# Second attention of a gated cross-attention block: score products in two key halves, maxima products between the transposed scores, output weights loaded later

**Profiler page.** The page is one execution under the profiler, slowest core; times in us unless marked ns, Lnnn a source line. Parts: engine busy times, 40 slices in busy tenths (PEclk is TensorE's granted clock), DMA queues, the critical chain, the costliest instruction groups (busy, mean ns, idle before and its releaser), DMA issues. The chain is left out here.

```text
span 988.3 us, 18532 instructions
## 1 busy us (share of the span) xinstructions
PE 948.9 (96%) x6876; PEld 824.1 (83%) x6876; DVE 636.9 (64%) x1102; ACT 479.9 (49%) x937; POOL 358.6 (36%) x255
## 2 busy tenths in 40 slices
PE   4989999999999999999999999999999998999996
PEld 3969988998999899899989988998987886677755
DVE  5577547646765674576567557646754666888856
ACT  4356336534643563365356336534624612665634
POOL 3435316333341443253336317233214721080033
PEclk9999999999999999999999999999999999999999
DMA  6021203200310211032021103300006213933001
GB/s 234 1 49 49 55 1 85 55 9 1 94 53 0 74 25 49 0 85 64 0 60 36 53 0 85 73 12 4 30 15 221 85 43 123 223 73 60 2 1 43
DMA packets 40677, 55.01 MB, mean 56 GB/s; under 512 B 8640, under 2 KB 20544, under 8 KB 40640
## 3 DMA queue, kind: packets, MB, share of 16 engines
q1 hardware_dynamic: 40064, 54.49, 20.4%
q10 hardware_dynamic: 576, 0.00, 0.0%
HBM read 50.22 MB, written 4.26 MB: 55 GB/s over the span
## 5 line engine op out<-in xcount | busy, mean ns | idle before, releaser
L437 DVE TENSOR_TENSOR ptL<-tbank,ptH 128x512 fp32r<-128x512 f32 x192 | 132.3, 689 | 69.4 <-ACT ptH L306 66.8
L306 ACT ACTIVATE ptH<-tbank 128x512 fp32r<-128x512 f32 x192 | 115.7, 603 | 110.5 <-PE tbank L553 110.2
L553 PE MATMUL tbank<-ident,probs 128*128 128x128 f32 x864 | 132.5, 276 | 6.5 <-DVE ptL L437 3.3
L450 DVE TENSOR_REDUCE negmax<-score 128x1 f32<-128x768 f32 x128 | 120.5, 951 | 9.6 <-PE score L80 9.1
L327 ACT ACTIVATE probs<-score,negmax 128x768 f32<-128x768 f32 x128 | 115.7, 904 | 17.4 <-DVE negmax L450 17.3
L78 PE MATMUL obank<-ptH,vH 128*128 128x256 f32 x384 | 121.3, 316 | 0.0
L408 DVE TENSOR_REDUCE sumsq<-probs 128x2 f32<-128x256 f32 (+1 forms) x80 | 42.0, 526 | 114.9 <-ACT probs L301 71.8
L553 PEld LDWEIGHTS tbank<-ident,probs 128*128 128x128 f32 x864 | 97.5, 140 | 17.3 <-DVE ptL L437 10.3
L216 POOL TENSOR_TENSOR rnorm<-sumsq,neg_half 128x2 f32<-128x2 f32 (+1 forms) x80 | 71.4, 896 | 107.3 <-DVE sumsq L410 107.1
L80 PE MATMUL obank<-ptH,vL 128*128 128x256 f32 x384 | 108.8, 283 | 0.0
L80 PE MATMUL score<-wkvH,kvT_lo 128*128 128x256 f32 x384 | 108.7, 283 | 0.0
(11 more groups left out here) (263 smaller groups left out, 2233.7 us busy)
## 6 DMA issues: line engine op xcount, KB each, us to landing
wqo_stage<-in_wq SPq DMA_DIRECT2D x9, 1024.0 KB, 5.8
wqo_stage<-in_wo SPq DMA_DIRECT2D x8, 1024.0 KB, 7.2
factors<-r_scratch SPq DMA_DIRECT2D x32, 256.0 KB, 3.9
wkv_stage<-in_wkv SPq DMA_DIRECT2D x9, 512.0 KB, 6.6
a_qS<-q_scratch SPq DMA_DIRECT2D x24, 128.0 KB, 5.2
ctx_stage<-in_ctxT SPq DMA_DIRECT2D x2, 1024.0 KB, 12.8
kS<-k_scratch SPq DMA_DIRECT2D x32, 64.0 KB, 4.2
q_scratch<-qpart SPq DMA_DIRECT2D x16, 128.0 KB, 1.9
```

The source lines that it names most:

```text
L306: act.activation(out, tbank[c % 2][:], ACT.Copy, scale=scale).then_inc(t_hi, 1)
L437: i = dve.tensor_tensor(out, tbank[c % 2][:], f32(hi), ALU.subtract)
L450: dve.tensor_reduce(negmax[:, m:m + 1], score[m % 2][:, 0:SKV], AX.X, ALU.max, negate=True).then_inc(s_max, 1)
L553: i = pe.transpose(tbank[c % 2][:, n * P:(n + 1) * P], block_in, S.ident[:])
```

**Old kernel.**

- time, median of 3 runs: 989.34 us (989.22 to 989.53)
- the profiled execution: its time: 990.12 us
- the profiled execution: its span: 988.3 us
- TensorE busy in the span: 948.9 us (96%)
- VectorE busy: 636.9 us (64%)
- ScalarE busy: 479.9 us (49%)
- GpSimd busy: 358.6 us (36%)
- score products (L1536): 128, mean 470 ns
- transposed scores (L1549): 256, mean 292 ns
- maxima products (L1562): 512, mean 271 ns
- value products (L1581): 512, mean 385 ns
- stretch 860 to 880 us: TensorE, VectorE, ScalarE busy: 20.00, 16.81, 12.46 us

**Computes.**

```python
q = (query @ Wq).reshape(b, sq, NUM_HEADS, HEAD_DIM).transpose(0, 2, 1, 3)
k = (key @ Wk).reshape(b, sk, NUM_KV_HEADS, HEAD_DIM).transpose(0, 2, 1, 3)
v = (value @ Wv).reshape(b, sk, NUM_KV_HEADS, HEAD_DIM).transpose(0, 2, 1, 3)
k = jnp.repeat(k, rep, axis=1)
v = jnp.repeat(v, rep, axis=1)
scale = HEAD_DIM ** (-0.5)
scores = jnp.einsum('bhqd,bhkd->bhqk', q, k) * scale
probs = jax.nn.softmax(scores, axis=-1)
out = jnp.einsum('bhqk,bhkd->bhqd', probs, v)
out = out.transpose(0, 2, 1, 3).reshape(b, sq, DIM)
return out @ Wo
```

**Modification.** Each score product over 512 keys becomes two of 256, in the order first half of both heads, second half of both heads; only the second half signals VectorE. The blocks of a unit are put in another order. The four loads of the output weights stand behind the operands of the second turn in the queue instead of ahead of all.

```diff
     def sync(sp):
-        wo_v = A.wo1.rearrange("(i s p r) n -> s p r i n", s=2, p=2, r=P // 4)
-        for s in range(2):
-            for pair in range(2):
-                at = 64 * pair + 32 * s
-                sp.dma_start(wo[at:at + 32, :, :], wo_v[s, pair]).then_inc(wo_in, 16)
...
             if i == 1:
+                wo_v = A.wo1.rearrange("(i s p r) n -> s p r i n", s=2, p=2, r=P // 4)
+                for s in range(2):
+                    for pair in range(2):
+                        at = 64 * pair + 32 * s
+                        sp.dma_start(wo[at:at + 32, :, :], wo_v[s, pair]).then_inc(wo_in, 16)
                 ffn.loads(sp)
...
             q = b * SQ + t * P
-            for s, rows in enumerate(half_rows):
-                e = 4 * m + 2 * t + s
-                wait_free("s", e)
-                pe.matmul(score_bank("s", e)[:], qS[rows, i % 2, j, q:q + P], kS[rows, i % 2, b * SC:(b + 1) * SC],
-                          start=True, stop=True).then_inc(pe_s, 1)
+            for part in range(2):
+                for s, rows in enumerate(half_rows):
+                    e = 4 * m + 2 * t + s
+                    if part == 0:
+                        wait_free("s", e)
+                    key = b * SC + part * SC // 2
+                    x = pe.matmul(score_bank("s", e)[:, part * SC // 2:(part + 1) * SC // 2], qS[rows, i % 2, j, q:q + P],
+                                  kS[rows, i % 2, key:key + SC // 2], start=True, stop=True)
+                    if part:
+                        x.then_inc(pe_s, 1)
...
             if m + 1 < NM:
                 scores(m + 1, 0)
-            for h in range(2):
-                scores_T(m, h)
-            for own in (True, False):
-                for h in range(2):
-                    add_maxima(m, h, own)
+            scores_T(m, 0)
+            add_maxima(m, 0, True)
+            scores_T(m, 1)
+            add_maxima(m, 0, False)
+            add_maxima(m, 1, True)
             if m + 1 < NM:
                 scores(m + 1, 1)
+            add_maxima(m, 1, False)
             if m % 2 == 0 and m >= 4:
                 transpose_o((m - 4) // 2)
```

**Predicted.** The prediction took the changed part of the second attention to be bound by TensorE's own work, with no idle time before any block. 989.3 less 2.2 and 0.3 gave 986.8 us, range 983.0 to 990.0.

**Outcome.** Run time stayed within half a per cent, down by 0.35%.

| | before | after |
|---|---|---|
| time, median | 990.59 us (9 runs, 989.22 to 991.47) | 987.03 us (9 runs, 985.15 to 989.63) |
| after over before | | 0.9965, 95% interval 0.9956 to 0.9974 |
| span of the profiled execution | 988.3 us | 985.3 us |
| first score product to first output projection | 831.55 to 942.91: 111.36 us | 831.65 to 939.95: 108.30 us |
| TensorE busy in the span | 948.9 us (96%) | 947.0 us (96%) |

The kernel is 3.5 us faster (0.9965 of 990.59). In the two profiled executions the whole gain lies in the stretch of the second attention, which became 3.06 us shorter; what stands behind it took 45.4 us in both.

A forecast was written before the change was run, and what follows sets the result against it.

The forecast's parts named there:

- ScalarE isn't what TensorE waits for: Second attention, block order: the first exponential can start some 0.3 us earlier, but TensorE does not wait for it; worth nothing.
- The split: Score products of the second attention: two pairs of 256 keys take 0.30 us, 0.03 to 0.04 us less, 2.2 us over 32 units.
- The new order I count as nothing: Order of blocks in a second-attention unit: it removes no product, so it was counted as worth nothing.
- a rival: Second-attention units: loads of maxima products hide under transposed products, 0.16 us a unit or 5 us more; no separate chance given.
- The risk named for the other side: First maxima products stall 0.1 us on their unit's last reduction and added loads show: 4 us lost against 2 gained, 991.5 us.
- The later loads of the output weights: Second turn of the second attention: stack loads go first, worth at most the 0.4 us score products waited on a transfer.

**Why the prediction was right, and where it was wrong.**

The prediction gave 986.8 us, 2.5 us less than before, in a range of 983.0 to 990.0 us. Measured were 987.03 us and a gain of 3.5 us. Direction and time came out, but by luck: the term that carried the sum was worth nothing, and the one set to nothing was the gain. A unit below is the work on two heads and 256 queries, of which the second attention has 32; the settled ones are those from the fifth on.

- **The main cause.** The new order of the blocks took away two waits of TensorE on the engines that use its banks. In the kernel before, every second settled unit held the transposed scores of its second key half 0.13 us until ScalarE's exponential of the unit before had left their bank, and every other unit held a score product 0.08 us until VectorE's reduction had left its bank. With the order alone changed, and 512-key products and loads as before, the kernel took 0.9963 (0.9951 to 0.9975) of the time, 3.7 us less. By the trace of the kernel before, the waits of the settled units sum to 14 x 0.135 = 1.9 us and 13 x 0.08 = 1.0 us, and the first four units, in which score products and transposed scores wait too, became 0.8 us faster (16.65 to 15.87 us from the first score product): 3.7 us, as much as the stretch of the second attention shrank by in a profile of the whole change in which no unit was held up. That the sum comes out so closely is chance: the settled units gained slightly more than these waits, and the last two units with what follows them to the output projection took 0.13 us longer. The wait for the exponential is shown by a run of its own, the next point; that for the reduction is read from the traces alone, where it is present before and absent after.
- **"ScalarE isn't what TensorE waits for" was the step that failed.** It was read from rows in which TensorE showed no idle time before any block. With the exponentials cut to half their columns and the order untouched, eight transposed products took 0.47 us instead of 0.61 us, and eight units 26.35 us instead of 26.93 us. That was a wait. The table of TensorE's idle time can't show one that is shorter than what is still in the pipeline: each product counts about 0.27 us from start to end, and the next ones start 0.12 us apart.
- **The split, forecast at 2.2 us, is worth nothing.** With it alone the kernel took 1.0006 (0.9996 to 1.0016) of the time and the stretch 111.35 us against 111.36 us. The forecast set two different things against each other: the whole time from a score block to the next block, 0.34 us, against the spacing of pairs inside a block of eight, 0.152 us (which held the hidden wait besides; without it the spacing is 0.12 us, and the forecast would have been further off). A block's first pair takes longer than that spacing. With the split alone, the second pair of a score block starts 0.22 us behind the first, whose record starts together with the load of its weights, and the next block 0.12 us behind the second: 0.34 us, as with one pair of 512. The half-array products do run two at a time, as the pairs start some 3 ns apart. The Trainium skill says so for products on different row groups (TensorE: Matmul & The Clock Gate, The mechanism), and the trace agrees. But they did so before the split too, and the split leaves the number of columns as it was.
- **"The new order I count as nothing" had a rival beside it**, in which maxima products between the transposed ones hide their weight loads, worth 5 us. The gain has that place but not that cause: with only the own maxima products of the first half moved between, eight units took 26.33 us, as good as the 26.35 us of the old order with short exponentials. Once the wait is away, hardly anything is left for the placement to hide.
- **The risk named for the other side**, that maxima products moved forward would stall on the last reduction of their unit, came in the first three units only, where their weights load 0.05 us behind the end of that reduction. In all others the load comes 0.28 us or more behind it: the score products came forward too, and the reductions with them.
- **The later loads of the output weights, forecast at 0.3 us,** shortened the stretch by 0.18 us alone, and the time by nothing measurable (0.9997, 0.9988 to 1.0005). The forecast took a row of 0.4 us for a wait on the queries of the second turn. That row is idle time of the weight loader, which is idle 0.41 us at the start of every settled unit, and the unit in question took 3.57 us with and without it, like every second unit. In the new order these loads do matter: with the order alone TensorE stood idle 0.64 us at the second turn, for queries that the faster units reached too early.

Open is 0.15 us in eight units (1.01 us gained by the order alone; 4 x 0.135 and 4 x 0.08 us are 0.86 us), and whether the 0.6 us that the later loads save in the new order shows in the time.

**What to carry to other kernels.**

An engine that a profile calls busy without a gap may still wait in every round: compare the starts of single instructions in equal blocks, and be suspicious where the same block takes 0.61 us in one unit and 0.47 us in the next. When a block is to be replaced by another, compare whole blocks with whole blocks; the spacing inside a long block leaves out what a block's first product costs. Before an idle time in the table of waits is taken for a cost, look whether the same gap stands in every round without that cause. A wait on a bank is cured without any less work by putting something that doesn't need the bank ahead of it, and by issuing earlier what the other engine has to work on.

**What the runs showed of the hardware.**

**A VectorE copy was held for a whole GpSimd instruction.** The profile after has one unit that took 0.81 us longer than its like (units 18 and 16). Its timeline shows where it comes from:

```profile
893.04 1.29 POOL L1163 TENSOR_TENSOR wkvL<-wkv_stage,wkvH 128x512 fp32r<-128x512 f32 x1
893.07 1.47 DVE L1471 COPY a_vcol<-v_rows 128x128 f32<-128x128 f32 x2
895.20 0.29 PEld L1538 LDWEIGHTS a_score<-kS,a_qS 64*128 64x128 f32 x3 [0.66 <-DVE a_negmax L1477]
895.20 0.50 PE L1538 MATMUL a_score<-kS,a_qS 64*128 64x256 f32 x3 [0.46 <-DVE a_negmax L1477]
```

A copy of 128x128 between SBUF tiles takes 0.22 us; the first of these two started 0.03 us behind a GpSimd instruction and took 1.33 us, to 0.08 us behind its end, and the reductions and score products stood behind it. In the second profile of the whole change the pair of copies took 0.67 us, and where GpSimd is quiet it takes 0.35 us. In the run with short exponentials one copy took 0.96 us and in that with the order alone 0.73 us, again to 0.08 us behind the end of a GpSimd instruction: it depends on where GpSimd is at that moment. The stretch was 108.30 us with the longest of these and 107.65 us without. That VectorE and GpSimd have one pair of SBUF ports between them, held by one of the two for a whole instruction, is what the Trainium skill states (SBUF — State Buffer, Who interferes with whom); the trace agrees.

**The clock at the end varies between executions of about the same work.** The granted clock fell from 2.4 to 1.2 GHz near the end of the kernel: 6.0 us ahead of the end in the second profile of the whole change and 6.4 us in that with short exponentials, in five other profiles 1.0 to 2.0 us ahead, and in that of the kernel before not within the span. In the second profile of the whole change TensorE had been busy 2.61 of the 4 us ahead of the fall, with gaps of up to 0.76 us; its last products of 512 columns then took 0.63 us instead of 0.39 us. In the two profiles with the early fall the work behind the second attention took 46.3 and 46.4 us, in the others 45.4 us. These 1.0 us are a third of the whole gain of 3.5 us, so a kernel that saves 1 us is better judged on its own stretch of the trace.
